# One head's product of C with B as two products of 64 stationary columns each

## The diff under test

Each product with 128 stationary columns becomes two with 64 columns, whose results go to partitions 0 to 63 and 64 to 127 of the same bank. The stationary operand of one product is then 64 rows by 64 columns, a quarter of the array; the four products of a chunk (two halves `h`, two heads `e`) lie on the four quarters. The moving operand, 128 columns of `CT`, is the same for both halves. The semaphore `g_full` counts two for each head instead of one, and VectorE waits for four counts a pair instead of two.

```diff
-    g_full, ag_done, y_full = counted("g_full", MH), counted("ag_done", MH), counted("y_full", MH)
+    g_full, ag_done, y_full = counted("g_full", 2 * MH), counted("ag_done", MH), counted("y_full", MH)
...
                 for c in range(NT):
                     cols = slice(c * P, (c + 1) * P)
-                    for e in range(2):
-                        r, p = slice(NS * e, NS * e + NS), ORDER[2 * k + e] // 2
-                        mm = pe.matmul(psG[e][:, cols], BT[r, p, cols], CT[r, p, cols], start=True, stop=True)
-                        if c == NT - 1:
-                            mm.then_inc(g_full[1], 1)
+                    for h in range(2):
+                        of = slice(c * P + 64 * h, c * P + 64 * h + 64)
+                        for e in range(2):
+                            r, p = slice(NS * e, NS * e + NS), ORDER[2 * k + e] // 2
+                            mm = pe.matmul(psG[e][64 * h:64 * h + 64, cols], BT[r, p, of], CT[r, p, cols], start=True,
+                                           stop=True)
+                            if c == NT - 1:
+                                mm.then_inc(g_full[1], 1)
...
-                    has(dve, g_full, s, 2 * k + 2)
+                    has(dve, g_full, s, 4 * k + 4)
```

## What the kernel has to compute

```python
H, N = (16, 64)                                  # heads, state
x = inp.reshape(B, T, H, ch)                     # B = 8, T = 512, ch = 8
logA = einsum('hoc,bthc->btho', W_logA, x)[..., 0] + b_logA[:, 0]
XBC = silu(einsum('hoc,bthc->btho', W_XBC, x) + b_XBC)
X, Bm, Cm = XBC[..., :ch], XBC[..., ch:ch + N], XBC[..., ch + N:]
cum = cumsum(swapaxes(logA, 1, 2), axis=-1)
A_ss = where(causal, exp(cum[..., :, None] - cum[..., None, :]), 0)
G = einsum('bihn,bjhn->bhij', Cm, Bm)
Y = einsum('bhij,bjhc->bihc', A_ss * G, X)
out = (gate * Y).reshape(B, T, D) @ W_out.T + b_out
```

## The kernel as it stood

| | |
|---|---|
| time, median of 3 runs | 1034.58 us (1030.57 to 1035.27) |
| profiled execution: its time, its span | 1030.66 us, 1028.8 us |
| mixer, seen by the products' first and last start | 30.6 to 317.7 us of the span |
| PE / PEld busy | 960.9 us (93%) / 713.2 us (69%) |
| DVE / ACT / POOL busy | 829.3 us (81%) / 701.7 us (68%) / 645.6 us (63%) |
| chain that ended last, shares of the span | PE 53%, POOL 13%, DVE 11%, issue 10%, ACT 9% |
| granted TensorE clock, mean | 0.98 |

### Profiler output for the unedited kernel

How to read it: one execution, slowest core, us unless ns; L and a number is a source line. 1 busy time by engine, 2 the same in 40 slices (tenths; PEclk the granted TensorE clock), 3 DMA queues, 4 the chain that set the end, 5 groups by cost and what they waited for, 6 DMA issues and landing times.

```text
span 1028.8 us, 28753 instructions
## 1 busy us (share of the span) xinstructions
PE 960.9 (93%) x11010; PEld 713.2 (69%) x11010; DVE 829.3 (81%) x1621; ACT 701.7 (68%) x1238; POOL 645.6 (63%) x509
## 2 busy tenths in 40 slices
PE   5999999999997779999999999999999999999987
PEld 2656766766666567677776877777768777777765
DVE  3487787787869789888889888888888888888763
ACT  4677587587684466686776867867768577676663
POOL 1424534533637776787777877878778778786830
PEclk9999899899989899999999999999999999999999
DMA  3400000000001210010101011101011111111000
GB/s 111 131 5 6 2 6 6 2 6 6 3 25 49 52 33 17 23 27 18 32 17 27 23 27 24 28 17 33 17 24 37 27 33 30 25 36 35 22 18 21
DMA packets 21026, 27.82 MB, mean 27 GB/s; under 512 B 3292, under 2 KB 13084, under 8 KB 20508
## 3 DMA queue, kind: packets, MB, share of 16 engines
q1 hardware_dynamic: 20892, 25.98, 9.9%
HBM read 8.18 MB, written 2.10 MB: 10 GB/s over the span
## 4 chain that ended last, share of the span: by engine, by line
PE 53%; POOL 13%; DVE 11%; issue 10%; ACT 9%; DVEq 0%; POOLq 0%; ACTq 0%
PE f_bank L1110 14%; PE m_G L453 5%; POOL f_ssq L1546 5%; PE f_bank L1296 5%; PE f_bank L1153 4%; PE f_bank L1319 4%; POOL f_rot L1550 3%; PE m_Y L339 3%; DVE f_hT_rest L1592 2%; POOL f_rot L1537 2%; PE f_bank L1281 2%; ACT m_CT L553 2%; DVE f_ssq L1732 2%; DVE m_AG L791 2%; ACT f_probs L1445 2%
## 5 line engine op out<-in xcount | busy, mean ns | idle before, releaser
L1537 POOL TENSOR_TENSOR f_rot<-f_rot,f_by_sin 128x512 f32<-128x512 f32 x128 | 169.4, 1327 | 113.8 <-DVE f_by_sin L1725 113.8
L622 POOL TENSOR_SCALAR_AFFINE_SELECT m_AG<-m_AG 128x512 f32<-128x512 f32 x128 | 97.4, 783 | 161.5 <-DVE m_AG L791 161.3
L1546 POOL TENSOR_TENSOR f_ssq<-f_ssq,half_neg 128x16 f32<-128x16 f32 x64 | 187.5, 2929 | 5.3
L1550 POOL TENSOR_TENSOR f_rot<-f_rot,f_ssq 128x1024 f32<-128x1024 f32 x64 | 121.8, 1903 | 10.0 <-POOL f_ssq L1546 1.3
L791 DVE TENSOR_TENSOR m_AG<-m_G,m_decay 128x512 f32<-128x512 f32 x128 | 82.3, 684 | 49.5 <-PE m_G L453 46.8
L1776 DVE TENSOR_REDUCE f_top<-f_bank 128x4 f32<-128x512 f32 x128 | 87.8, 686 | 24.0 <-PE f_bank L1319 24.0
L1722 DVE TENSOR_TENSOR f_rot<-f_bank,f_cos 128x512 f32<-128x512 f32 x128 | 87.5, 683 | 18.7 <-ACT f_sq L1438 18.6
L1438 ACT ACTIVATE f_sq<-f_bank 128x512 f32<-128x512 f32 x128 | 75.9, 593 | 36.2 <-PE f_bank L1110 29.2
L1451 ACT ACTIVATE f_V_here<-f_bank 128x512 f32<-128x512 f32 x64 | 38.3, 599 | 87.3 <-PE f_bank L1110 87.3
L1110 PE MATMUL f_bank<-f_wqkv_first,f_hT_first 128*128 128x512 f32 x192 | 95.1, 495 | 0.0
L1778 DVE TENSOR_TENSOR f_less<-f_bank,f_top 128x512 f32<-128x512 f32 x128 | 88.5, 692 | 4.4
(11 more groups left out here) (168 smaller groups left out, 2433.3 us busy)
## 6 DMA issues: line engine op xcount, KB each, us to landing
f_V_prev<-f_V_here SPq DMA_DIRECT2D x112, 130.0 KB, 2.3
f_w<-wf SPq DMA_DIRECT2D x2, 1557.0 KB, 7.3
X<-x SPq DMA_DIRECT2D x8, 256.0 KB, 2.9
out<-X SPq DMA_DIRECT2D x7, 256.0 KB, 2.8
m_w_whole<-wm SPq DMA_DIRECT2D x1, 1096.0 KB, 7.0
m_of_i<-m_cum_parts SPq DMA_DIRECT2D x48, 8.0 KB
m_of_j<-m_cum_parts SPq DMA_DIRECT2D x48, 8.0 KB
const<-consts SPq DMA_DIRECT2D x1, 720.0 KB, 4.4
```

What stands on the lines that cost most here:

```text
L622: pool.affine_select(ag, ag, pattern=[[0, NT], [1, P]], compare_op=ALU.is_ge, fill=0.0, base=0, channel_multiplier=-1).then_inc(causal_don ...
L1537: pool.tensor_tensor(rot[:, u % 2, part], rot[:, u % 2, part], by_sin[:, part], ALU.add).then_inc(rot_done[0], 1)
L1546: pool.tensor_tensor(rnorm[:, :], ssq_c[:, :], half_neg[:, :], ALU.pow).then_inc(rnorm_done[0], 1)
L1550: pool.tensor_tensor(heads, heads, rnorm[:, :].unsqueeze(2).broadcast_to([P, 2 * HEADS, DH]), ALU.mult).then_inc(unit_done[0], 1)
```

## Measured

About level: a run takes 0.4% less time than it did.

Over 19 runs each, the changed kernel took 1028.26 us in the median (1025.39 to 1035.06) and the kernel before 1033.25 us (1029.20 to 1036.32). The ratio is 0.996, with a 95% interval of 0.9944 to 0.9977, so 2.4 to 5.8 us less. In a later session the change took 1028.34 us against 1030.69, ratio 0.9976 (0.9947 to 1.0005): the change's median was the same in both sessions, and the kernel before was 2.6 us quicker in the later one. The profiled execution took 1025.39 us, with a span of 1023.5 us.

A forecast was written before the change was run, and what follows sets the result against it. TensorE was taken to set the mixer's pace in some 47 of 64 groups; 0.08 to 0.12 us each gives 3.8 to 5.6 us, less about a quarter, so 3 to 4 of 1034.6 us: 1031.0 us, range 1024.0 to 1037.0.

The forecast's parts named there:

- the saving a group: In the mixer, each group of products was to take 1.04 to 1.08 us, 0.08 to 0.12 us less than before.
- the step on the pitch: In the mixer's groups, 16 records were put 59 ns apart, 118 ns for what will be four records.
- the wide loads: In the mixer's groups, weight loads of 128 columns, 52 ns apart, may be what holds the group.
- the attention's scores: In the attention, products of 64 rows by 64 columns, taken as model: 32 records in 1.04 us, 25 ns apart.
- the product with x: A product on four column strips, taken as model: 1.08 us for 32 records.
- their first loads hide behind other matmuls: In the attention's scores, a reservation about the 1.04 us for 32 records; no size given.
- three groups of four: In the mixer, a shorter group shortens the path in about three cases of four, some 47 of 64 groups.
- a quarter that is given back: Of 3.8 to 5.6 us over 47 groups, about a quarter is lost to ScalarE's or VectorE's wait.
- The rival: In the mixer's groups, instruction issue holds records at 40 ns: 1.5 us a group, 16 us more, 1050 us; slower chance 0.09.
- The clock: In groups or transposes at half clock, 2.01 us a group instead of 1.09; a few could equal the whole gain.

## Review

### Why the prediction was right in its outcome, and where a step was wrong

**The outcome.** Predicted were 1031.0 us in a range of 1024 to 1037, a gain of 3 to 4 us, and within 0.5% as the likeliest. Measured were 1028.26 us against 1033.25 and a ratio of 0.996 (0.9944 to 0.9977), about 4.1 us less; in a second session the ratio was 0.9976 (0.9947 to 1.0005), 2.5 us less. So the direction and the size came true, but the size partly by luck: the saving a group was taken 1.4 to 2.1 times too large. The forecast also started from 1034.58 us, a median of three runs, which is 1.3 us above the kernel before's median of 19.

**The main cause.** A group is what TensorE computes of `G` for a pair of heads, 64 times in the program. It became 58 ns shorter, 1104 instead of 1162 ns from first start to last end, and TensorE's next product starts 57 ns earlier. 53 of the 58 ns are the group's first gap: the second pass of the two heads' products starts 213 ns after the first with 128 stationary columns, and the second pass of the four products with 64 columns, on the quarters of the array, 160 ns after the first. TensorE comes to each group from products of another array form (128 rows by 16, 32 or 128 columns, or 6 or 80 rows by 128), and the group's first loads start together with its first matmuls, so nothing hides them. The second round of loads began 109 ns after the first with 128 columns and 55 ns after it with 64. By the Trainium skill, page "TensorE: Matmul & The Clock Gate", section "LDWEIGHTS (loading the stationary operand)", a load takes about its columns divided by 1.2 in ns; an estimate from that is 107 ns for 128 and 53 ns for 64. The trace agrees to 2 ns. That the 53 ns belong to the entry and not to a place in the group was shown by moving the entry: with the first chunk whole and the later ones in quarters the gap of 160 ns appeared in the middle of the group.

**What was wrong: the step on the pitch.** The prediction divided a group by its records, got 59 ns from one to the next, took the wide loads (52 ns apart) as what may hold all of it, and expected 1.04 to 1.08 us a group, from the attention's scores and the product with x. Twice those 59 ns is the mean gap from pair to pair, and it mixes one gap of 213 ns at the entry with six gaps of 112 ns. In the steady part 128 columns already streamed as fast as the quarters do, 112 against 109 ns for the same work. So the group is 1.10 us, and the saving 0.06 instead of 0.08 to 0.12 us. The model mattered too. The scores' 32 records took 1.04 us and have no entry gap: their passes come 110 ns apart from the first on, since their first loads ran some 210 ns ahead of their first matmul, beside the mask's products of the same form. The prediction named this ("their first loads hide behind other matmuls") and gave it no price.

**How much of it reaches the end.** The prediction had three groups of four, from TensorE's share of the chain (47 of 64), less a quarter that is given back, together 0.55. Lengthening the groups of the kernel before gives a little more: with the first chunk's products issued three times (448 ns more a group), only the first chunk in quarters (156 ns) and only the later chunks in quarters (145 ns), a sequence at the full clock grew by 0.66, 0.69 and 0.66 of the sum over its eight groups. With two thirds, 58 ns in 64 groups are 3.7 us in the sum and 2.5 us in the time, a ratio of 0.9975. The second session's 0.9976 agrees, though its interval reaches from 0.9947 to no gain at all; the first had 4.1 us, and its interval reaches down to 2.4 us. In the change's own two profiles the sequences at the full clock were only 0.2 us shorter than before, 0.4 of the sum, with single ones from 35.66 to 37.36 us, so the share for a shorter group isn't settled. With the measured 58 ns the prediction's own share would have given 2.0 us; that it said 3 to 4 us comes of the saving taken too large. The change's median was 1028.3 us in both sessions and the kernel before was at 1033.25 and 1030.69 us, so what the sessions disagree in lies in the runs of the kernel before, and why is open.

**What wasn't foreseen: the counts.** VectorE waits for two counts of a semaphore a pair before and for four now. Where it waits for the products, the change brings it nothing: it starts 145 ns after a group's last end instead of 73, so 1104 + 145 = 1249 ns after the group's start instead of 1162 + 73 = 1235. The counts come 42 to 43 ns apart, and VectorE starts 23 ns after the last. With two counts again in the changed kernel it started 93 ns after the end, 52 ns sooner, and the kernel wasn't measurably faster, with ratios of 0.9978 and 0.9981 in two sessions beside 0.996 and 0.9976 for the change. What remains as the source of the gain is TensorE's own occupancy; that how soon VectorE gets each G matters was not seen, within intervals of 0.2 to 0.3% to either side. The same page of the Trainium skill, section "The cost: per-tile semaphore tail", has 26.3 ns in the tail for each count; an estimate for two counts is 53 ns. The 52 ns agree with that, but the single counts don't: they are 42 to 43 ns apart, and the 52 ns are two such steps less 34 ns by which the first count came later.

**The rival.** The way to the slow side was 40 ns a record from the issue of twice the instructions, a group of 1.5 us and 1050 us. The records came 27 ns apart in the mean, so issue didn't hold them at 40 ns. Whether it has a part in the 109 ns a pass wasn't tested.

**The clock.** It was named as the uncertain part, and rightly so. The change had eight groups wholly or partly at 1.2 GHz in its first profile and four in its second, the kernel before nine. A stretch of 6.8 us at half made a sequence of the kernel before 2.4 us longer, which is the size of the change's gain, and the first product of a group started anywhere between 28.1 and 30.6 us of the span in eight profiles, four with the change's products and four with others. So the 5.3 us between the first two profiles aren't a measure of the change; the medians of many runs are.

### What to carry to other kernels

Don't divide the time of a group of packed products by the number of its records: look at the first gap apart from the others. Where this kernel's short group was entered from another array form, the load of its first stationary operand was paid in full, and halving its width gave back 53 ns once a group. That held only while the whole group kept one form; two forms in one group cost more than they gained (156 and 145 ns here). And a first price of a shorter group is the share that lengthening it shows, in stretches of equal clock (here two thirds); the change itself may return less of it (here 0.4 in two profiles).

### What the runs showed of the hardware that was not expected

- A change of form between halves (64 x 128) and quarters (64 x 64) inside an uninterrupted group cost 107 ns from quarters to halves and 99 ns the other way over the usual gap between passes, and after it the first gap of an entry came again, 101 and 51 ns over the usual one; the two kernels with mixed groups were slower by 0.34% and 0.53%. The Trainium skill, page "TensorEngine Tiling (Array Packing)", section "Key Properties", says that changing the mode, and not merely the tile, drains TensorE; the traces agree, with the 107 and 99 ns.
- Counts of one semaphore by matmuls that end within 20 ns came 42 to 43 ns apart, and VectorE started 23 ns after the last: with four counts 145 ns after the group's end, with two 93 ns, and with two in the kernel before 73 ns.
- With more work on TensorE its clock stayed up: with 448 ns more a group the mixer had 7 us at 1.2 GHz instead of 27 us, and the mean granted clock of the runs was 0.985 to 0.990 instead of 0.968 to 0.978. By the sequences' lengths that gave back about 7 us of a dose that would otherwise have cost 19 us.
